# A drain on GpSimd behind each row transfer in three stages of a graph network kernel

**Profile.** How to read it: one execution, slowest core, us unless ns; L and a number is a source line. 1 busy time by engine, 2 the same in 40 slices (tenths; PEclk the granted TensorE clock), 3 DMA queues, 4 the chain that set the end, 5 groups by cost and what they waited for, 6 DMA issues and landing times. The chain is left out here.

```text
span 8599.4 us, 137239 instructions
## 1 busy us (share of the span) xinstructions
PE 5115.3 (59%) x48309; PEld 4289.0 (50%) x48310; DVE 5240.4 (61%) x9018; ACT 1647.6 (19%) x3235; POOL 4291.4 (50%) x4139
## 2 busy tenths in 40 slices
PE   2554545554545432232555536999985777777777
PEld 1333333333333322232555426999984666666665
DVE  5666666666666543334445556666655777777773
ACT  0111111111111100002111321000012333333333
POOL 3665656565565455530555533555521555555550
PEclk7777777767667666665666758999985998998895
DMA  3222222222222255441000221111112333333330
GB/s 101 88 88 83 88 73 88 87 85 86 88 77 83 54 101 102 90 71 56 22 22 22 89 49 21 25 26 25 26 14 80 95 95 95 95 95 95 97 96 8
DMA packets 385050, 597.51 MB, mean 69 GB/s; under 512 B 154735, under 2 KB 314531, under 8 KB 369635
## 3 DMA queue, kind: packets, MB, share of 16 engines
q1 hardware_dynamic: 241258, 470.49, 18.3%
q0 software_dynamic: 132896, 116.77, 6.8%
q10 hardware_dynamic: 10454, 4.04, 0.2%
HBM read 517.19 MB, written 211.55 MB: 85 GB/s over the span
## 5 line engine op out<-in xcount | busy, mean ns | idle before, releaser
L316 POOL DMA_INDIRECT pay_d<-row,place x1632 | 1708.1, 1047 | 1229.1 <-DVEq L517 669.6
L410 PE MATMUL win<-onehot,val 128*128 128x128 f32 x4998 | 822.8, 326 | 329.1 <-DVEq L517 254.6
L410 PEld LDWEIGHTS win<-onehot,val 128*128 128x128 f32 x4998 | 737.9, 232 | 471.0 <-DVEq L517 319.2
L1822 PE MATMUL g_win<-g_hot,y_part 128*128 128x128 bf16 x14994 | 871.3, 220 | 132.4 <-DVE g_hot L1871 100.5
L2226 POOL DMA_INDIRECT m_from_src<-from_src_d,m_row x459 | 481.9, 1050 | 907.2 <-PE m_pre L2262 375.6
L1822 PEld LDWEIGHTS g_win<-g_hot,y_part 128*128 128x128 bf16 x14994 | 855.6, 98 | 145.7 <-DVE g_hot L1871 100.7
L1802 POOL DMA_INDIRECT g_x<-xg_d,g_row x459 | 578.1, 1260 | 636.7 <-PE g_win L1822 433.4
L385 PE MATMUL pair<-hot_hi,hot_lo 128*128 128x392 bf16 (+3 forms) x1632 | 313.5, 362 | 882.3 <-DVE hot_hi L449 546.7
L510 DVE TENSOR_TENSOR onehot<-near_dve,drel 128x896 f32<-128x896 f32 x357 | 389.3, 1091 | 577.2 <-PE deg L414 423.8
L385 PEld LDWEIGHTS pair<-hot_hi,hot_lo 128*128 128x128 bf16 x1632 | 206.8, 133 | 1027.8 <-issue 761.7
L719 POOL DMA_INDIRECT r_x<-in_x,r_row x459 | 436.8, 952 | 440.7 <-PEq L759 252.5
(11 more groups left out here) (431 smaller groups left out, 11276.1 us busy)
## 6 DMA issues: line engine op xcount, KB each, us to landing
m_hot_t<-drow_d SPq DMA_DIRECT2D x52, 1568.0 KB
scan_d<-in_none SPq DMA_DIRECT2D x51, 1034.2 KB
lo_row<-lo_d SPq DMA_DIRECT2D x51, 1024.0 KB
m_grid<-pay_d SPq DMA_DIRECT2D x52, 882.0 KB
pay_d<-in_fill SPq DMA_DIRECT2D x51, 882.0 KB
grid<-pay_d SPq DMA_DIRECT2D x51, 882.0 KB
pay_d<-in_fill SPq DMA_DIRECT2D x51, 648.0 KB
row<-in_pay SPq DMA_DIRECT2D x51, 576.0 KB
```

The source lines that it names most:

```text
L316: pool.indirect_dma_start(a["pay_d"][:, :], bass.IndirectOffsetOnAxis(ap=place[j][:, c:c + 1], axis=0), row[j][:, c, :], None).then_inc(ro ...
L410: mm(win[:, :], val[u % 2][:, s, :], onehot[u % 2][:, s, :], start=(u == 0 and s == 0), stop=(u == NS - 1 and s == SUB - 1))
L1822: last = mm(win[:, h, 0:W], k.y[q][:, t, h * P:(h + 1) * P], hot[u][:, s, :], start=(t == 0 and q == 0), stop=(t == NT - 1 and q == 2))
```

**Starting point.**

| | before |
|---|---|
| time, median of 3 | 8609.81 us |
| profiled execution | 8600.97 us, span 8599.4 us |
| busy PE / DVE / ACT / POOL | 5115.3 / 5240.4 / 1647.6 / 4291.4 us |
| first pass, 97 to 2950 us: busy PE / DVE / ACT / POOL | 1428.39 / 1809.42 / 450.75 / 1708.09 us |
| layer 0's list, 2992 to 3830 us | 244.56 / 337.46 / 71.55 / 436.80 us |
| layer 1's scatter, 4071 to 4845 us | 441.44 / 384.50 / 118.79 / 444.56 us |
| granted TensorE clock in the three, share of full speed | 0.71, 0.62, 0.68 |

**Reference program.**

```python
# layer 0: two weighted sums over the edges, by target
h_low  = relu(segment_sum(w_low[:, None]  * (x @ W_low)[src],  dst, n))
h_high = relu(segment_sum(w_high[:, None] * (x @ W_high)[src], dst, n))
...      # mixed with relu(x @ W_mlp) by a softmax over three scores
# layer 1: sum, maximum and mean of the edge attributes, by source
seg_sum = segment_sum(edge_attr, row, N); seg_max = segment_max(edge_attr, row, N)
seg_mean = seg_sum / maximum(count, 1)
h = relu(concatenate([seg_sum, seg_max, seg_mean, u[batch]], 1) @ W1 + b1) @ W2 + b2
# layer 2: Gaussian-weighted sums of x @ g by target; layer 3: edge MLP, sum by target, GRU
...
```

**Change tried.** A `drain` on GpSimd is added behind the indirect transfer in the loops over the columns, in the first pass, layer 0's list and layer 1's scatter. It makes GpSimd's queue wait until the instructions ahead of it have left GpSimd. The indirect transfers of the later layers (lines 1802, 2226 and 2229) stay as they are.

```diff
@@ placing
                         pool.indirect_dma_start(a["pay_d"][:, :], bass.IndirectOffsetOnAxis(ap=place[j][:, c:c + 1], axis=0),
                                                 row[j][:, c, :], None).then_inc(rows_out[j], 16)
+                        pool.drain()
```

**Estimate beforehand.** The ring of VectorE, TensorE and ScalarE was taken to set the first pass's pace, GpSimd's waits covering most drain handling. Uncovered rows, 7 us in the list and perhaps 13 us in the scatter, summed to about 20 us: 8630 us, between 8545 and 8735.

**Effect.** New time over old: 1.4567, so slower.

| | before | after |
|---|---|---|
| time, median of 10 | 8628.38 us | 12566.37 us (12551.53 to 12584.96) |
| ratio to before | | 1.4567, 95% interval 1.4543 to 1.459 |
| span of the profiled execution | 8599.4 us | 12567.9 us |
| first pass, start of the first row to start of the last | 97.1 to 2939.0: 2841.9 us | 96.6 to 5359.8: 5263.2 us |
| layer 0's list | 2992.5 to 3816.6: 824.1 us | 5408.0 to 7177.9: 1769.9 us |

The three stages lose 2421.3, 945.8 and 605.4 us, 3972.5 us together; the spans differ by 3968.5 us. All of the loss is where the drains are. The lower granted clock is not its cause: in the first pass TensorE's busy time did not rise (1428.39 us before, 1391.57 us after).

A forecast was written before the change was run, and what follows sets the result against it.

The forecast's parts named there:

- GpSimd already begins a row only after the one before has ended, so the drain finds little to wait for: In all three stages: a drain behind a row transfer adds only its handling, estimated at 0.08 us.
- The size taken for it, 0.08 us a row: Drain handling on GpSimd, taken from VectorE: 2.6 us per 32-row block, 131 us in first pass, 37 us each other stage.
- The slack: GpSimd's waits, claimed to exceed the drains' cost: 669.6 us in first pass, 252.5 us in list, 223.6 us in scatter.
- The strongest way to slower: Gap of 0.30 us between rows paid twice, 765 us over 2550 rows, about 100 us uncovered: 8715 us; slower by over 1% 0.26.

**Why the prediction was wrong.**

The prediction was 8630 us, within 1% of before; the kernel took 12566 us, 1.457 times the time. The main cause: a drain behind an indirect transfer keeps GpSimd's queue waiting until that transfer has landed, so 2550 transfers that had overlapped run one after another. Where the trace has the landing, in 306 rows of the scatter, the drain ended 0.07 us after it. With each drain replaced by a wait on the transfer's completion semaphore the kernel took 12553.45 us, the same gap of 2.01 us between rows, and there the profile names the landing as what ended it.

- **The step that failed: "GpSimd already begins a row only after the one before has ended, so the drain finds little to wait for".** The 0.97 us of a row's record were taken for the whole row. The landing comes 2.1 us after the issue in the scatter, and the drain, which starts 0.22 us ahead of the row and lasts 2.45 us, ends 2.22 us after the row began. Before the change the next row began at 1.27 us, while the last packet of the first ended only at 1.77 us. A wait until the instructions ahead have left GpSimd, as the drain is described above the diff, is thus too little for an indirect transfer. The Trainium skill's page "Perfetto Trace Analysis", section "DMA Instruction — SWDGE (GPSIMD)", says it: the profiler's end is "when the last DSP finishes generating descriptors (T6), not when the DMA engines finish moving the data (T9)." The trace agrees: 0.97 us recorded, 2.1 us to landing.
- **The size taken for it, 0.08 us a row, came from VectorE's drains between ordinary operations.** The measured size is 1.70 us in a usual row of the first pass: 1.27 us from the row's record to the end of the drain (2.24 less 0.97), and 0.43 us because the next row then needs 0.73 us to start in place of 0.30 us. The handling of a drain was even overrated: a second drain right behind the first took 41 ns, and a drain behind GpSimd's ordinary instructions ended 0.05 us after the last of them.
- **The slack was real, but too small.** GpSimd did wait 669.6 us for VectorE in the first pass, 13.1 us for each of 51 blocks, and those waits are gone. But 32 rows of 1.70 us are 54 us, four times as much. GpSimd became the engine that sets the pace, and VectorE's wait for the grid, which follows a block's rows, rose to 3183.3 us. In the list and the scatter the nine rows of a step would take 15 us more by the same size, where GpSimd had waited about 5 us a step for other engines. The loss was 18.5 us a step in the list, where the drain lasts 2.76 us in the median, and 11.9 us in the scatter.
- **The strongest way to slower was of the wrong kind.** It had the gap of 0.30 us paid twice, 765 us in all and about 100 us on the path (its 8715 us are 5 us more than this sum). A fixed price for each drain was tried, with two drains in place of one: 12655.55 us, 0.035 us for each further drain.
- **Nothing allowed for the other traffic.** A row that is waited for also waits behind the transfers of SyncE: where these were issued, the gaps behind two rows were 5.79 and 5.07 us, the first packet of the first row started 4.09 us after the row began in place of 1.54 us, and such rows make about 340 us of the first pass. In the list about one row of each step had a gap of mostly 6 to 7 us beside SyncE's load and clears.

With the gathered rows 4.5 times as wide and drains in the list alone, the drain grew from 2.757 to 3.127 us while the row's own instruction stayed at 0.952 us; without drains the same wide rows left the time at 8620.84 us. The length of the transfer counts only where it is waited for. The Trainium skill's page "DMA: Bandwidth & Descriptors", section "Anatomy of one DMA — SWDGE (gpsimd) path", gives a fixed cost of about 2.0 us, most of it the receipt of the write, plus bytes over 436 thousand in us. The 2.1 us to landing agree with the size of its fixed part, but not with the share of the receipt: in the scatter 1.54 us pass before the first packet of a row starts, which leaves 0.6 us from there to the landing. For the 114,688 bytes more of a wide row the page's figure makes an estimate of 0.26 us, where 0.37 us were measured. In both the measurement decides.

Still open: what in the drain reads the landing. The runs show that its end follows the landing, 0.07 us behind it, not by which signal.

**What to carry to other kernels.**

Before putting a drain behind instructions, ask what they leave in flight: behind ordinary instructions it ended 0.05 us after the last one, behind an indirect transfer it cost 1.70 us a row. The record of an indirect transfer on GpSimd ended at 0.97 us of the 2.1 us to its landing here, so take the landing from the DMA view or from the engine that waits for it, and reckon the loss of overlap as (landing + restart - old period) x count (here, with the end of the drain as the landing, 2.24 + 0.73 - 1.27 = 1.70 us a row), against the slack of the engine in each stage. An order that some reader needs belongs in a wait by that reader, as it was here before the change.

**What the runs showed of the hardware that was not expected.**

- A drain on GpSimd waits for the landing of the indirect transfer ahead of it and ended 0.07 us after it: 2.46 us as a rule, 7.18 us beside large transfers of SyncE in the first pass, 41 ns with nothing in flight.
- After the drain the next row began 0.73 us later, after a row without a drain 0.30 us later; a wait on the completion semaphore left the same gap, 2.01 us from record to record, as the drain did.
- Rows 4.5 times as wide, 67.7 MB in the list in place of 15.0 MB, cost no time while transfers overlapped: 817.4 us for the list against 824.1 us.
